# A two-layer block on eight cores: the first pass over the weights in another order, and the later subtiles walking their weights back and forth

## The chip, the cores and the metric

One Trainium2 chip, eight cores. Each core has its own sequences and runs the same program on them; nothing is exchanged. The metric is the device time of the slowest core, in microseconds. Engines: TensorE (PE, matrix products into PSUM), VectorE (DVE), ScalarE (ACT), GpSimd (POOL) and SyncE (SP, which here only issues DMAs).

## The reference

The block has two halves, each with a residual and a layer norm. x is (16, 2048, 1024), so a core has 2 sequences of 2048 rows.

```
q, k, v = split(x @ w_qkv); q = elu(q)+1; k = elu(k)+1      # 16 heads of 64
run_kv_f, run_ks_f = decay scans over time of k*v and k     # decay a = sigmoid(alpha)
run_kv_s, run_ks_s = the same                               # decay b = sigmoid(beta)
out_f = q*run_kv_f / max(sum_d(q*run_ks_f), 1e-6)           # out_s likewise
attn  = concat(out_f, out_s) @ w_out                        # 2048 -> 1024
x = layernorm(x + attn)
h = silu(x @ wg.T) * (x @ wu.T)                             # 1024 -> 3072, int weights / 127
x = layernorm(x + h @ wd.T)                                 # 3072 -> 1024
```

The q, k, v and output weights arrive in f32; gate, up and down weights as int32.

## The kernel before

**Tiling.** A sequence is cut into 4 subtiles of 512 rows, 8 subtiles (sg 0 to 7) in all. The products of one subtile: k, q and v for four pairs of 128 columns (`k0 q0 v0` to `k3 q3 v3`, 16 matmuls each); a small product per pair and half that sums over heads (`den`); the output projection in two column halves w0 and w1 (8 steps of 8 matmuls each, four PSUM banks); gate and up in 24 units g0 to g23 (8 matmuls for gate, 8 for up); and the down projection n0, n1. In the code's indices, U is a unit and M a chunk of two units.

**Order.** Every engine runs a written list of tokens. `steps` (L93) walks them: a prologue list (`PE_PRO`, `ACT_PRO`, `DVE_PRO`), a cycle list for each subtile, and an end list. A cycle holds w and g of its own subtile, n of the one before, and k, q, v and den of the next, mixed so that VectorE's scans (eight a pair, `sk` and `sv`, L1030) run beside the units. The prologue computes q, k, v and the scans of subtile 0; cycle 0 is the first cycle, in which subtile 1 takes its turn in q, k, v.

**The first pass over the weights.** The weights come from HBM in their wide types once (q, k, v and output) or a few times (gate, up, down), are narrowed to bf16 and stored in HBM scratch, from which later subtiles load them. The q, k, v tiles (12 of 1 MB, `cq0` to `cq11`) and the output tiles (8 of 1 MB, `cwp0` to `cwo7`) are staged in three f32 buffers that lie in `hbuf` (L391) and cast by ScalarE (L897). SyncE issues both, the store of a cast tile and then the staging of the tile three further on (`fill_a`, L454). The output tiles go to `ring`, six slots of one step each, shared with later output and down tiles. The int32 tiles go through four buffers `pst`, cast by GpSimd (L631).

**Waits around the change.** A cast of q, k, v tile i overwrites `wq_buf` slot i mod 3, so it waits until the product that read the slot has run and tile i-3 is stored (L906, L907). Output tiles 3 to 7 wait likewise for ring slots (L912, L913). The first attention residual (`z`, L1103) waits for the last step of its projection half; w1 waits for the z that frees its banks. Then `nma`, `sqa` (variance, L958), `y` (L1123), transposes of y on TensorE (`ty`), their copies by ScalarE (`ey`, L921), and g0. For a later subtile, `load_wq` (L496), `load_gu` (L503) and `load_ring` (L522) load every tile again, on SyncE in the order of TensorE's list. GpSimd issues the loads of x with a cast (L625) and the stores of the output (L657).

## Time and profile before

| | us |
|---|---|
| timed runs | 1717.73, 1718.02, 1724.51 (median 1718.02) |
| span of the profiled execution, slowest core | 1722.8 |
| its own time: it is not listed apart; the timed run nearest above its span | 1724.51 |
| spans of the eight cores | 1708.9 to 1722.8 |
| TensorE busy | 1607.4 (93%) |
| VectorE, ScalarE, GpSimd busy | 987.2, 725.7, 330.8 |
| mean granted TensorE clock, core 0 | 0.976 |
| DMA moved | 374.95 MB, mean 218 GB/s |

A busy time is a sum over the whole span; 93% says nothing of where the other 7% lie. The page's second part cuts the span in 40 slices, and a query can cut it finer. A wait row names who released the engine last; an idle time in brackets behind an instruction is the gap in front of it.

### The profile page before, as it was taken

The page shows a single profiled execution, that of the slowest core. Times are in us where ns is not written, and L with a number is a line of the kernel's source. Part 1 is how long each engine was busy: PE and PEld are TensorE (multiplying, and loading weights), DVE is VectorE, ACT ScalarE, POOL GpSimd, SP SyncE. Part 2 cuts the span into 40 slices and gives each one's busy share as a digit, 9 for nine tenths or more (in the row PEclk, how much of TensorE's full clock was granted, in tenths as well). Part 3 has the DMA queues.
Part 4 walks back from the last instruction along what each step waited for, and adds up shares of the span by engine and source line. Part 5 has one row for each costly group of instructions (what it writes and reads, how often), then busy time and mean ns, then how long its engine had stood idle before and what let it go on. Part 6 is the DMA issues. An engine that isn't in the chain of part 4 may idle for free.

```text
span 1722.8 us, 24013 instructions; the slowest of 8 cores (1708.9 to 1722.8 us)
## 1 busy us (share of the span) xinstructions
PE 1607.4 (93%) x7247; PEld 725.9 (42%) x7394; DVE 987.2 (57%) x1170; ACT 725.7 (42%) x823; POOL 330.8 (19%) x284
## 2 busy tenths in 40 slices
PE   5675699899999999999999999999999999999998
PEld 2232344344444444444444444444444444444443
DVE  3964777366774687466764657545864556612212
ACT  3662556134551265423561355421664245611412
POOL 0003164253442522242310411001100000000000
PEclk9888899899999999999999999999999999999999
DMA  8979699787997979878886968756655645354931
GB/s 246 258 223 300 208 241 285 253 239 234 282 280 241 268 241 261 249 239 279 238 238 198 267 193 248 207 183 198 208 153 179 168 149 183 123 159 124 288 126 49
DMA packets 173999, 374.95 MB, mean 218 GB/s; under 512 B 68403, under 2 KB 68404, under 8 KB 173876
## 3 DMA queue, kind: packets, MB, share of 16 engines
q1 hardware_dynamic: 165812, 351.40, 67.7%
q0 software_dynamic: 8064, 22.02, 4.9%
q8 instruction: 64, 1.05, 0.2%
q14 instruction: 59, 0.48, 0.1%
HBM read 320.93 MB, written 46.14 MB: 213 GB/s over the span
## 4 chain that ended last, share of the span: by engine, by line
PE 78%; DMA 8%; ACT 5%; issue 3%; SPq 3%; DVE 2%; POOL 1%; another core or an unknown queue 0%; ACTq 0%; DVEq 0%; POOLq 0%
PE C_ps L723 16%; PE D_ps L723 15%; PE A_ps L691 10%; PE D_ps L832 7%; PE C_ps L832 7%; PE C_ps L808 6%; PE D_ps L808 6%; PE B_ps L691 5%; DMA pst<-wu 3%; ACT junk L958 1%; SPq L490 1%; DMA wo_s<-ring 1%; DMA xy<-x 1%; PE B_ps L768 1%; ACT L995 1%
## 5 line engine op out<-in xcount | busy, mean ns | idle before, releaser
L723 PE MATMUL C_ps<-y1T,wg_buf 128*128 128x512 bf16 x1510 | 362.6, 381 | 11.1 <-ACT sgb L995 9.8
L723 PE MATMUL D_ps<-y1T,wu_buf 128*128 128x512 bf16 x1501 | 361.8, 381 | 3.8 <-POOL wu_buf L631 2.0
L1132 DVE TENSOR_TENSOR hbuf<-D_ps,sgb 128x512 bf16<-128x512 f32 x192 | 130.4, 682 | 202.0 <-PE D_ps L723 113.4
L995 ACT ACTIVATE sgb<-C_ps,cv_sb 128x512 bf16<-128x512 f32 x192 | 129.1, 687 | 250.6 <-PE C_ps L723 229.7
L723 PEld LDWEIGHTS C_ps<-y1T,wg_buf 128*128 128x128 bf16 x1536 | 149.9, 98 | 196.0 <-issue 19.6
L723 PEld LDWEIGHTS D_ps<-y1T,wu_buf 128*128 128x128 bf16 x1536 | 150.9, 98 | 185.5 <-issue 6.2
L958 ACT ACTIVATE junk<-work,stat 128x1024 bf16<-128x1024 f32 x60 | 68.8, 1147 | 362.2 <-DVE stat L1117 229.1
L691 PE MATMUL A_ps<-xT,wq_buf 128*128 128x512 bf16 x880 | 201.7, 379 | 0.8
L631 POOL CAST wu_buf<-pst 128x1024 bf16<-128x1024 int32 x96 | 131.7, 1394 | 332.2 <-PE D_ps L723 288.4
L832 PE MATMUL C_ps<-ring,hbuf 128*128 128x512 bf16 x609 | 183.3, 381 | 4.3 <-DMA ring<-wd_s 3.5
L832 PE MATMUL D_ps<-ring,hbuf 128*128 128x512 bf16 x614 | 184.3, 381 | 0.5
L631 POOL CAST ring<-pst 128x1024 bf16<-128x1024 int32 x96 | 122.1, 1277 | 275.9 <-PE D_ps L808 162.8
L808 PE MATMUL C_ps<-ring,concat 128*128 128x512 bf16 x471 | 145.0, 388 | 20.7 <-DVE work L1103 15.6
L808 PE MATMUL D_ps<-ring,concat 128*128 128x512 bf16 x470 | 143.7, 386 | 1.1 <-DVE hbuf L1132 0.5
L1030 DVE TENSOR_TENSOR_SCAN runs<-dcols_sb,states_sb,kphi 128x512 f32<-128x512 f32 x96 | 130.8, 1413 | 4.4 <-DVE kphi L1044 4.4
L691 PEld LDWEIGHTS A_ps<-xT,wq_buf 128*128 128x128 bf16 x896 | 87.7, 98 | 105.6 <-issue 0.2
L1030 DVE TENSOR_TENSOR_SCAN runs<-dcols_sb,states_sb,kvb 128x512 f32<-128x512 f32 x96 | 125.6, 1360 | 4.1 <-DVE kvb L1055 4.1
L1088 DVE SCALAR_TENSOR_TENSOR concat<-denc,runs 128x1024 bf16<-128x1024 f32 x64 | 80.6, 1264 | 64.7 <-ACT denc L947 64.7
L995 ACT ACT_TABLE_LOAD x73 | 93.7, 1283 | 35.1 <-PE C_ps L723 33.8
L944 ACT ACTIVATE denc<-B_ps,cv_sb 128x1024 f32<-128x1024 f32 x64 | 71.3, 1114 | 82.8 <-PE B_ps L768 78.2
L657 POOL DMA_DIRECT2D out<-work x28 | 19.0, 683 | 445.3 <-DVE work L1183 443.1
L691 PE MATMUL B_ps<-xT,wq_buf 128*128 128x512 bf16 x438 | 100.6, 379 | 0.5
(138 smaller groups left out, 1522.9 us busy)
## 6 DMA issues: line engine op xcount, KB each, us to landing
pst<-wu SPq DMA_DIRECT2D x96, 512.0 KB, 7.9
pst<-wd SPq DMA_DIRECT2D x96, 512.0 KB, 5.4
wq_buf<-wq_s SPq DMA_DIRECT2D x84, 512.0 KB, 5.4
wg_buf<-wg_s SPq DMA_DIRECT2D x80, 512.0 KB, 4.9
ring<-wo_s SPq DMA_DIRECT2D x112, 256.0 KB, 3.2
wu_buf<-wu_s SPq DMA_DIRECT2D x48, 512.0 KB, 5.0
ring<-wd_s SPq DMA_DIRECT2D x72, 256.0 KB, 3.1
pst<-wg SPq DMA_DIRECT2D x32, 512.0 KB, 7.5
```

The costliest lines, as they stand in the source:

```text
L631: g.tensor_copy(dst, pst[:, n % 4 * 1024:n % 4 * 1024 + 1024]).then_inc(g_cast, 1)
L657: g.dma_start(out=out_d[sq, r0:r0 + 128, :], in_=work[:, c * DM:(c + 1) * DM]).then_inc(s_out, 16)
L691: m = t.matmul(ps[:, sub * 512:sub * 512 + 512], wq_buf[:, woff + ki * 128:woff + (ki + 1) * 128], x_t(sg)[:, ki * ST:(ki + 1) * ST], star ...
L723: m = t.matmul(ps[:, U % 2 * 512:U % 2 * 512 + 512], wbuf[:, woff + ki * 128:woff + (ki + 1) * 128], y1T[:, ki * ST:(ki + 1) * ST], start= ...
L808: m = t.matmul(w_bank(sg, h2, c), concat[:, kt * ST + c * 128: kt * ST + (c + 1) * 128], ring[:, (n % NR) * 1024 + dec * 512: (n % NR) * 1 ...
L832: m = t.matmul(n_bank(sg, a, c), hbuf[:, kt * ST + c * 128: kt * ST + (c + 1) * 128], ring[:, (n % NR) * 1024 + half * 512: (n % NR) * 102 ...
L944: s.activation(denc[b][:], B_ps[:], AF.Ln, bias=cvap("tiny")).then_inc(a_ln, 1)
L958: s.activation(junk[:], work[:, c * DM:(c + 1) * DM], AF.Square, bias=stat[:, so + 8 + c:so + 9 + c], accum_out=stat[:, so + 12 + c:so + 1 ...
L995: s.activation(sgb[U % 4][:], C_ps[:, U % 2 * 512:U % 2 * 512 + 512], AF.Silu, scale=cvap("inv127")).then_inc(a_sil, 1)
L1030: v.tensor_tensor_scan(dst[:, dec * 512:(dec + 1) * 512], dcols_sb[:, dec * 8 + j:dec * 8 + j + 1] .broadcast_to([128, 512]), src[:, jj * ...
L1088: v.scalar_tensor_tensor(concat.ap().rearrange("p (d e t) -> p d e t", d=2, e=NJ)[:, :, 2 * a + b, :], two(denc[b].ap()), INV_EPS, two(kv_ ...
L1132: v.tensor_tensor(hbuf[:, a * ST:(a + 1) * ST], D_ps[:, U % 2 * 512:U % 2 * 512 + 512], sgb[U % 4][:], OP.mult).then_inc(v_h, 1)
```

## The change

- **Staging.** The 12 + 8 f32 tiles form one list `ASEQ`. Five staging buffers instead of three: three in `hbuf`, two in `work` (free once x of subtile 0 is cast to bf16). SyncE now only stages; the 20 stores are issued by GpSimd (`store_a`). The loads of x for subtile 0 are issued by ScalarE. The five small constants come behind the first staged tile on SyncE.
- **Homes.** Each of the eight output chunks of the first pass has its own place: three in `ring`, two in `xy[2]`, one in `sgb`, two in `y1T`. No cast waits for a ring slot. The second half's chunks are taken in the order 7, 6, 5, 4. The three in `ring` stay there for subtile 1.
- **Order.** Cycle 0 gets lists of its own. k0 of subtile 1 and its two ScalarE reads (`ek0@1`) move into the prologue; the first two projection steps come before `den3.1`; the rest of cycle 0 is written anew.
- **Back and forth.** Odd subtiles take q, k, v pairs and gate and up chunks in descending order, so that the last pair and the last three chunks of one subtile are the first of the next and are not loaded again. Which tiles are cast again and when they are stored (`gu_last`) changes with it.

```diff
+PE_PRO = ("k0 q0 v0 k1 den0.0 den0.1 q1 v1 k2 den1.0 den1.1 q2 v2 k3 den2.0 den2.1 "
+          "tx0 tx1 tx2 tx3 q3 v3 k0@1 den3.0 wp0.1 den3.1 wp2.5")
+PE_C0 = ("wp6.7 v0 q0 wy0.3 den0.0 wy4.5 den0.1 wy6.7 k1 v1 ty0 ty1 ty2 ty3 q1 "
...
+ACT_PRO = ("c0 c1 ek0 c2 c3 eq0 c4 rc0.0 rc0.1 ek1 c5 c6 eq1 c7 rc1.0 rc1.1 ek2 "
+           "c8 c9 eq2 c10 rc2.0 rc2.1 ek3 c11 ex0 ex1 ex2 ex3 eq3 c12 c13 "
+           "rc3.0 rc3.1 ek0@1 c14 c15 c16 c17 c18 c19")
+ACT_C0 = ("eq0 rc0.0 rc0.1 sqa0 sqa1 ek1 ey0 ey1 ey2 ey3 eq1 "
...
+DVE_C0 = ("kphi0 sk0.0 sk0.1 z0.0 z0.1 z0.2 z0.3 kv0 sv0.0 sv0.1 qphi0 dr0.0 dr0.1 "
+          "stc0 nu0.0 nu0.1 of0.0 of0.1 z1.0 z1.1 nma0 z1.2 z1.3 nma1 y0 y1 "
...
+def pair_of(sg, a):
+    return a if sg % 2 == 0 else NPR - 1 - a
...
+def chunk_of(M):
+    sg, i = divmod(M, NCK)
+    return i if sg % 2 == 0 else NCK - 1 - i
...
+W0_CHUNK = (0, 1, 2, 3, 7, 6, 5, 4)
+ASEQ = [("q", i) for i in range(12)] + [("w", i) for i in range(8)]
+A_NO = {item: k for k, item in enumerate(ASEQ)}
+A_SLOT = [k % 5 if k < 18 else k - 18 for k in range(20)]
+A_BEFORE = [max([m for m in range(k) if A_SLOT[m] == A_SLOT[k]], default=None)
+            for k in range(20)]
...
+A_WORK = max(k for k in range(20) if A_SLOT[k] > 2)
...
+def ring_kept(n):
+    return n < W_STEPS + NR
...
+def gu_last(kind, m):
+    if kind == "g":
+        return 1 if m < 9 else 2
+    return 2 if 3 <= m < 6 or m >= 9 else 3
...
+def gu_kept(M):
+    return M >= NCK and M % NCK < 3
...
+    def ast(k):
+        t = A_SLOT[k]
+        if t < 3:
+            return hbuf[:, t * 4096:t * 4096 + 4096].bitcast(F32)
+        return work[:, (t - 3) * 2048:(t - 3) * 2048 + 2048]
+    def wo_home(a):
+        if a < 3:
+            return ring[:, a * 2048:a * 2048 + 2048]
+        if a < 5:
+            return xy[2][:, (a - 3) * 2048:(a - 3) * 2048 + 2048]
+        if a == 5:
+            return sgb[:]
+        return y1T[:, (a - 6) * 2048:(a - 6) * 2048 + 2048]
...
+        def stage_a(k):
+            if A_BEFORE[k] is not None:
+                s.wait_ge(a_cast, A_BEFORE[k] + 1)
+            elif A_SLOT[k] > 2:
+                s.wait_ge(v_x0, 2 * (A_SLOT[k] - 2))
+            kind, i = ASEQ[k]
             for half in range(2):
-                src = (wq_in[i][:, half * 1024:half * 1024 + 1024] if i < 12
-                       else wo_in[2 * (i - 12) + half])
-                s.dma_start(out=ast(i)[:, half * 1024:half * 1024 + 1024],
-                            in_=src).then_inc(s_ast[i % 3], 16)
+                src = (wq_in[i][:, half * 1024:half * 1024 + 1024]
+                       if kind == "q" else wo_in[2 * W0_CHUNK[i] + half])
+                s.dma_start(out=ast(k)[:, half * 1024:half * 1024 + 1024],
...
-        def fill_a(i):
-
-            s.wait_ge(a_cast, i + 1)
-            if i < 12:
-                t = i % 3
-                s.dma_start(out=wq_s[i],
-                            in_=wq_buf[:, t * 2048:(t + 1) * 2048]).then_inc(
-                                st_wq[i], 16)
-            else:
-                n = 2 * (i - 12)
-                s.dma_start(
-                    out=wo_s[n:n + 2].rearrange("s p f -> p s f"),
-                    in_=ring[:, n % NR * 1024:(n % NR + 2) * 1024].rearrange(
-                        "p (s f) -> p s f", s=2)).then_inc(st_wo[n // 2], 16)
-            if i + 3 < 20:
-                stage_a(i + 3)
         def fill_p(n):
...
+            if idx % NPR == 0:
+                return
+            i = 3 * pair_of(*divmod(idx, NPR)) + t
             s.wait_ge(st_wq[i], 16)
+            if idx == NPR + 1:
+                s.wait_ge(st_wq[3 * (NPR - 1) + t], 16)
...
+            if gu_kept(M):
+                return
...
-        for c in range(NCH):
-            s.dma_start(out=work[:, c * DM:(c + 1) * DM],
-                        in_=x_in[0, c * 128:c * 128 + 128, :]).then_inc(
-                            s_x0[c], 16)
-        stage_a(1)
-        stage_a(2)
-        for i in range(9):
...
+        for dst, src in ((ident_sb, ident_in), (cv_sb, cv_in), (ab_sb, ab_in),
+                         (ones1_sb, ones1_in), (bones_sb, bones_in)):
+            s.dma_start(out=dst[:], in_=src).then_inc(s_const, 16)
+        for k in range(1, 20):
+            stage_a(k)
         for n in range(4):
             stage_p(n)
-        for i in range(14, 18):
-            fill_a(i)
-        load_gu(0)
-        load_gu(1)
-        for kind, sg, a, b in steps("", PE_CY, PE_END):
+        load_wq(NPR + 1, 0)
+        for kind, sg, a, b in steps("", PE_C0, PE_CY, PE_END):
...
                 if sg == 1 and kind == "q" and a == 0:
-                    load_gu(2)
+                    for M in range(3):
+                        load_gu(M)
...
+            if sg == 2:
+                g.wait_ge(p_ring, 10)
+                for i in (3, 4):
+                    g.wait_ge(st_wo[W0_CHUNK[i]], 16)
...
+        def store_a(k):
+            g.wait_ge(a_cast, k + 1)
+            kind, i = ASEQ[k]
+            if kind == "q":
+                g.dma_start(out=wq_s[i], in_=wq_slot(i % 3)).then_inc(
+                    st_wq[i], 16)
+            else:
+                g.dma_start(out=wo_s[W0_CHUNK[i]], in_=wo_home(i)).then_inc(
+                    st_wo[W0_CHUNK[i]], 16)
...
+        for i in range(6):
+            store_a(A_NO["q", i])
         g.wait_ge(v_q, 2)
         cast_x(1)
-        for M in range(3):
-            cast_gu(M)
+        for i in range(6, 12):
+            store_a(A_NO["q", i])
+        for i in (6, 7, 5):
+            store_a(A_NO["w", i])
+        cast_gu(0)
+        for i in (3, 4):
+            store_a(A_NO["w", i])
+        cast_gu(1)
+        for i in range(3):
+            store_a(A_NO["w", i])
+        cast_gu(2)
         for sg in range(NSG):
...
+        for c in range(NCH):
+            s.dma_start(out=work[:, c * DM:(c + 1) * DM],
+                        in_=x_in[0, c * 128:c * 128 + 128, :]).then_inc(
+                            s_x0[c], 16)
...
-            if kind == "cq":
-                pr, t = divmod(a, 3)
-                if pr:
-                    s.wait_ge((p_k, p_q, p_v)[t], pr)
-                    s.wait_ge(st_wq[a - 3], 16)
-                cast(a, wq_buf[:, t * 2048:(t + 1) * 2048])
-            elif kind == "cwp" or (kind == "cwo" and sg == 0):
-                n0 = 2 * a
-                if n0 >= NR:
-                    s.wait_ge(p_ring, n0 + 2 - NR)
-                    s.wait_ge(st_wo[a - 3], 16)
-                cast(12 + a, ring[:, n0 % NR * 1024:(n0 % NR + 2) * 1024])
+            if kind == "c":
+                what, i = ASEQ[a]
+                if what == "w":
+                    dst = wo_home(i)
+                    if i >= 6:
+                        for used in (p_k, p_q, p_v):
+                            s.wait_ge(used, NPR)
+                else:
+                    pr, t = divmod(i, 3)
+                    dst = wq_slot(t)
+                    if pr:
+                        s.wait_ge((p_k, p_q, p_v)[t], pr)
+                        s.wait_ge(st_wq[i - 3], 16)
+                s.wait_ge(s_ast[A_SLOT[a]], 32 * A_USES[a])
+                s.activation(dst, ast(a), AF.Copy).then_inc(a_cast, 1)
             elif kind == "ex":
...
+                        v.wait_ge(a_cast, A_WORK + 1)
...
+                        if h2 == 1 and sg == 0:
+                            kt = dec * NJ + 6 - 2 * (j // 2) + j % 2
```

ScalarE, end of the prologue and begin of cycle 0. `ring<-hbuf` are casts of output tiles; `ebuf<-A_ps`, `kphi<-A_ps` after the denc rows are `ek0` of subtile 1. Before:

```order
L897 ACTIVATE ring<-hbuf 128x2048 x2
L944 ACTIVATE denc<-B_ps,cv_sb 128x1024
L947 ACTIVATE denc<-denc 128x1024
L944 ACTIVATE denc<-B_ps,cv_sb 128x1024
L947 ACTIVATE denc<-denc 128x1024
L897 ACTIVATE ring<-hbuf 128x2048 x4
L929 ACTIVATE ebuf<-A_ps 128x1024
L932 ACTIVATE kphi<-A_ps 128x1024
L897 ACTIVATE ring<-hbuf 128x2048 x2
L958 ACTIVATE junk,stat<-work,stat 128x1024 x2
```

The same place now:

```order
L1025 ACTIVATE ring<-work 128x2048
L1058 ACTIVATE denc<-B_ps,cv_sb 128x1024
L1061 ACTIVATE denc<-denc 128x1024
L1058 ACTIVATE denc<-B_ps,cv_sb 128x1024
L1061 ACTIVATE denc<-denc 128x1024
L1043 ACTIVATE ebuf<-A_ps 128x1024
L1046 ACTIVATE kphi<-A_ps 128x1024
L1025 ACTIVATE ring<-work 128x2048
L1025 ACTIVATE xy<-hbuf 128x2048 x2
L1025 ACTIVATE sgb<-hbuf 128x2048
L1025 ACTIVATE y1T<-hbuf 128x2048 x2
L1050 ACTIVATE ebuf<-A_ps 128x1024
```

The two reads of subtile 1's first k stand ahead of six casts, where four of them stood ahead of it; `eq0` (the last row) stands behind all eight.

GpSimd, from the program's start. `xy<-x` is x of subtile 1; the casts are gate and up chunks 0 to 2. Before:

```order
L625 DMA xy<-x 128x1024 x4
L631 CAST wg_buf<-pst 128x1024 x2
L631 CAST wu_buf<-pst 128x1024 x2
L631 CAST wg_buf<-pst 128x1024 x2
L631 CAST wu_buf<-pst 128x1024 x2
```

Now:

```order
L749 DMA wq_s<-wq_buf 128x2048 x6
L709 DMA xy<-x 128x1024 x4
L749 DMA wq_s<-wq_buf 128x2048 x6
L752 DMA wo_s<-y1T 128x2048 x2
L752 DMA wo_s<-sgb 128x2048
L715 CAST wg_buf<-pst 128x1024 x2
L715 CAST wu_buf<-pst 128x1024 x2
L752 DMA wo_s<-xy 128x2048 x2
L715 CAST wg_buf<-pst 128x1024 x2
L715 CAST wu_buf<-pst 128x1024 x2
```

Six stores of q, k, v tiles stand ahead of the loads of x, six behind, and the first casts stand behind three stores of output tiles.

## Rows read from the trace of the kernel before

**Rows 1.** which engines are busy: the page's 40 slices of 43 us each
```profile
PE   5675699899999999999999999999999999999998
...
DMA  8979699787997979878886968756655645354931
```

**Rows 2.** stretches: us, busy time of engines with counts, clock, DMA share, GB/s
```profile
25.00:50.00 25.00, 16.34 (x61) 6.34 (x60) 16.68 (x16) 15.25 (x13) 0.00 (x0) 0.89 0.98 288
100.00:125.00 25.00, 19.15 (x87) 8.52 (x88) 14.33 (x14) 17.32 (x13) 0.00 (x0) 0.86 0.66 216
125.00:150.00 25.00, 9.67 (x45) 4.21 (x43) 6.41 (x6) 5.65 (x4) 4.16 (x4) 0.80 1.00 293
225.00:250.00 25.00, 24.89 (x116) 11.35 (x116) 21.42 (x18) 9.16 (x11) 17.73 (x13) 1.00 1.00 251
275.00:300.00 25.00, 24.16 (x111) 10.85 (x112) 18.91 (x19) 17.89 (x18) 9.53 (x8) 1.00 1.01 271
340.00:540.00 200.00, 197.94 (x903) 89.88 (x921) 135.16 (x150) 86.87 (x100) 75.94 (x62) 1.00 0.87 257
```

**Rows 3.** what TensorE waited for in 0:420: total us, times, longest
```profile
PE C_ps L808 <- DVE work L1103: 15.6, 1, 15.6
...
PE B_ps L768 <- POOL wu_buf L631: 6.3, 1, 6.3
...
PE C_ps L808 <- DMA ring<-wo_s: 4.5, 1, 4.5
```

**Rows 4.** VectorE in order of time: start us, us, operation, idle before
```profile
73.67 1.22 DVE L1044 SCALAR_TENSOR_TENSOR kphi<-ebuf,kphi 128x1024 f32<-128x1024 f32 x1
...
94.21 1.22 DVE L1044 SCALAR_TENSOR_TENSOR kphi<-ebuf,kphi 128x1024 f32<-128x1024 f32 x1
...
114.69 2.35 DVE L1088 SCALAR_TENSOR_TENSOR concat<-denc,runs 128x1024 bf16<-128x1024 f32 x2
143.35 1.23 DVE L1044 SCALAR_TENSOR_TENSOR kphi<-ebuf,kphi 128x1024 f32<-128x1024 f32 x1 [26.31 <-ACT kphi L932]
144.82 4.81 DVE L1030 TENSOR_TENSOR_SCAN runs<-dcols_sb,states_sb,kphi 128x512 f32<-128x512 f32 x4 [0.24 <-DVE kphi L1044]
```

**Rows 5.** ScalarE in order of time
```profile
71.12 3.71 ACT L897 ACTIVATE wq_buf<-hbuf 128x2048 bf16<-128x2048 f32 x2
77.03 1.02 ACT L936 ACTIVATE ebuf<-A_ps 128x1024 f32<-128x1024 f32 x1 [2.20 <-PE A_ps L691]
...
139.51 1.91 ACT L897 ACTIVATE ring<-hbuf 128x2048 bf16<-128x2048 f32 x1 [15.03 <-DMA hbuf<-wo]
...
168.34 1.15 ACT L958 ACTIVATE junk<-work,stat 128x1024 bf16<-128x1024 f32 x1 [10.36 <-DVE stat L1117]
...
184.80 1.92 ACT L921 ACTIVATE y1T<-D_ps 128x1024 bf16<-128x1024 bf16 x2
```

**Rows 6.** TensorE in order of time
```profile
165.62 0.59 PE L808 MATMUL D_ps<-ring,concat 128*128 128x512 bf16 x2
...
194.57 1.89 PE L723 MATMUL C_ps<-y1T,wg_buf 128*128 128x512 bf16 x8
...
313.53 3.62 PE L691 MATMUL A_ps<-xT,wq_buf 128*128 128x512 bf16 x16
316.99 0.59 PE L808 MATMUL C_ps<-ring,concat 128*128 128x512 bf16 x2
...
332.05 1.01 PE L808 MATMUL C_ps<-ring,concat 128*128 128x512 bf16 x2 [4.54 <-DMA ring<-wo_s]
...
338.40 1.89 PE L691 MATMUL B_ps<-xT,wq_buf 128*128 128x512 bf16 x8
```

**Rows 7.** GpSimd in order of time
```profile
60.91 2.27 POOL L625 DMA_DIRECT2D xy<-x  x4 [60.22 <-DVE qb L1065]
```

**Rows 8.** time to landing of GpSimd's loads of x, then its stores of the output
```profile
DMA to landing us min/median/max: 8.0/14.7/19.7
...
DMA to landing us min/median/max: 3.7/9.3/17.4
```

222 lines of the change are left out of this document (113 added, 109 removed), and 5 rows, old and new, of the table DVE_C0.

## The prediction

> **What bounds the kernel now.** I read the page's slices first. TensorE stands at 9 tenths from slice 9 on, below that only in the first eight or so [rows 1]; in the long stretch from 340 us it is busy 197.94 of 200 us at full clock [rows 2]. So nothing after 340 us can be worth much, and a change to the first 340 us can be worth the idle time there. The stretches tell what is short in it: TensorE works 9.67 of 25 us at 125 to 150 while the DMA engines are full, and at 100 to 125 the DMA engines stand at 0.66 [rows 2]. Work for the queues is missing where it could have been done, and piles up behind.
>
> The waits say whom TensorE blames: 15.6 us for VectorE's z, 6.3 us near g1, 4.5 us for an output tile [rows 3]. The first is the largest, so I followed it back. VectorE is free at 117.0 (114.69 + 2.35) and stands idle for 26.31 us until ScalarE has read subtile 1's first k [rows 4]. ScalarE was late because it stood in a cast waiting 15.03 us for a staged output tile, and the read is behind that cast in its list [rows 5]. That is the one large stall: an in-order engine held by a transfer that its next work doesn't need.
>
> Before 117 the limit is VectorE: pair 2 begins at 73.67, pair 3 at 94.21, so a pair takes 20.5 us and is nearly gapless [rows 4]. Faster staging buys nothing there.
>
> So I cut the first 340 us at four marks: P = 117.0, VectorE done with subtile 0; W = 166, TensorE done with w1 (last row 165.62); G = 194.6, g0; E = 313.5, the last unit [rows 6].
>
> **P: the prologue.** The start gains and loses: x goes out in parallel on ScalarE, but the constants now queue behind a 1 MB tile. I take 0, bounds -3 and +3, since VectorE's own list is unchanged and each side moves at most a transfer or two (3 MB at the 288 GB/s of 25 to 50 us are 10 us [rows 2]).
> The stores are the risk. q, k, v tile 9 may be cast only when tile 6 is stored. Now that store stands on GpSimd behind the four loads of x. These are issued when VectorE has done the second q, at 60.91 [rows 7], and in this trace their landings take 8.0 to 19.7 us; plain stores from the same queue take 3.7 to 17.4, median 9.3 [rows 8]. Two loads' worth of queueing in front: 61 + 19.7 = 81, and a store behind them 3.7 more, 85. The two casts of tiles 8 and 9 ran at 71.12, over at 74.8, and the read of q2 followed at 77.03 [rows 5]. With tile 9 cast at 85 to 87 the read begins at 87, ten late; VectorE, which has no slack, stands for it. If x lands earlier because SyncE's queue is thinner by the stores, it is less. Bounds 0 and 15; I take 7. The other casts have 18 us or more between a store and its use, as a pair takes 20.5 us, and only a landing at the upper end of the rows is late. P moves from 117 to 124.
>
> The Trainium skill (DMA: Bandwidth & Descriptors, Anatomy of one DMA — SWDGE (gpsimd) path) gives about 2.0 us plus the bytes over 436 GB/s for such a transfer. The trace disagrees: 9.3 us median for a 512 KB store where that fit would give an estimate of 3.2. By that fit nothing would be late.
>
> **P to W.** Before 48.6 us (165.6 - 117.0). Now `ek0@1` stands right behind rc3.1, and VectorE goes on at once with kphi0 and four scans (1.23 + 4.81, some 6.2 with gaps [rows 4]): the 26.31 us are gone. What is late next is the projection. Full-clock price: 16 matmuls take 316.99 - 313.53 = 3.46 us [rows 6]. Steps 0 to 3 are done by P; steps 4 to 7 need the third and fourth output tile. Behind ek0@1 come two casts of 1.9 (ready P + 3), then 32 matmuls, 7 us: P + 10, with something for low clock. z0 runs beside v0 and q0 (7), then wy0.3 (7): P + 24. VectorE meanwhile does kv0 and four scans (6), and waits for q0's reads, which stand behind all eight output casts. The last two tiles are staged only after casts 15 and 16, at P + 3 and P + 5, and need 1 MB each, 4 us at the 272 GB/s worked out below, plus some 4 of latency and of stores beside them: P + 10 and P + 14; ScalarE is through at P + 16, qphi0 done P + 19, the den products at P + 21 to 22. So TensorE and VectorE meet, neither far ahead. Then wy4.5, wy6.7 and two den: 7.8. W = P + 32. Bounds 29 and 42, the latter if the two tiles land 10 us late as the 15.03 us wait shows is possible [rows 5]. Saved: 48.6 - 32 = 16.6.
>
> **W to G.** Before 194.6 - 165.6 = 29.0. In it ScalarE's squares begin at 168.34 and the last copy of y ends at 186.7 [rows 5], since q0's reads, den and `of` stand in between, and then k1, v1 and q1 are mostly still to do. Now that pair is finished before z1. z1 and its sums 2.7, two squares with their Ln and Exp 3.4 each, y1 1.5, its transposes 1.9, while k1 and v1 run beside: 12.9; then q1, 3.46. ScalarE: ek1 and four copies after the squares, 9.4 + 1.9 + 3.8 = 15.1. G = W + 16.5. Bounds 15 and 20. Saved 12.5.
> G falls to 124 + 32 + 16.5 = 172.5, from 194.6: 22.1 earlier.
>
> **G to E.** 118.9 us before (313.5 - 194.6). TensorE's list of units is the same. The 6.3 us near g1 stay: the den there needs pair 1's scans, and the kphi that starts them stands as far ahead of g0 as before. The supply can fall short. Every gate and up chunk is 2.1 MB of int32, and four buffers pace it. To the end of E the DMA engines must still move, from P + 3 on: 2 staged tiles (2.1 MB), 8 output stores (4.2), 12 chunks (25.2), x (3.1), 9 tiles of q, k, v (4.7), rest 1: 40.3 MB. The mean of the full stretches 125, 225 and 275 is (293 + 251 + 271)/3 = 272 GB/s [rows 2]: 148 us, to 275, and with some 11 us for the transposes of x that SyncE issues in a block, 286. The last chunk is wanted four products of 8 matmuls, 6.9 us, before E, at 284 by the sum so far. That is even; before, the same count held 4 MB of gate stores more and five chunk loads for subtile 1, which are now later or gone. I take 118.9 again, bounds -6 (the waits go) and +15 (all at 251 GB/s: 40.3 MB take 12.5 us more, to 298.5, 14.5 behind 284). E = 291.4, still 22.1 earlier.
>
> **Behind E.** Before, SyncE came late to the output tile for step 22, TensorE waited 4.54 us, and the next 16 matmuls took 338.40 - 332.05 = 6.35 instead of 3.46 at the lower clock [rows 6]. Subtile 1's first three chunks are now kept, so SyncE has nothing between: 4.5 + 2.9 = 7.4 saved, bounds 0 and 8.
> Later subtiles: by the program's loops 84 loads of q, k, v tiles become 63, 128 bf16 loads of gate and up 90, and 224 int32 tiles 216, all of 0.52 MB: 67 transfers, 35 MB fewer, beside a TensorE that is busy 99% [rows 2]. I cost them at nothing, since TensorE's products hide these loads before and after. In subtile 1 more gate chunks are cast than before and DMA is at 0.87 already: I put +2 at most against -2 for small waits that go. Sum 0.
>
> Sum: 22.1 + 7.4 = 29.5 us. Against the profiled execution (span 1722.8, run 1724.5) that is 1695; against the median of the runs, 1718.0, it is 1688.5. I say 1688.
>
> **Rivals.**
> - Prompt stores: GpSimd's stores land as fast as the fastest row, 3.7 us, and x as fast as its own, 8.0 (by 70): tile 6 is stored at 74 and nothing shifts P. For it: SyncE's queue is thinner by the stores. Against it: the medians 9.3 and 14.7 [rows 8]. 7 us less: 1681. The Trainium skill's fit, named above, would have it so.
> - Supply: the units start early and starve. For it: the even count above, and only four int32 buffers. Against: the queues are empty for a third of 100 to 125, which deeper staging can fill [rows 2]. At 251 GB/s throughout, 15 of the 29.5 are given back: 1703.
> - ScalarE is held by a staged tile once more, now ahead of q0's read, which stands behind eight casts. For it: the 15.03 us at 139.51 [rows 5]. Against: six of the eight are staged early, with five buffers. If the whole wait comes back between P and W, 1688.5 + 15 = 1704.
> - Slow software queue (the slower side): in the prologue the cast of a tile waits for the store of the tile three before it, and the pair waits for the cast. A pair's 20.5 us leave some 18 for a store. If stores through GpSimd took S, the three pairs behind the first would each grow by S - 18. The gain outside the prologue is 29.5 + 7 = 36.5, so it decides from S = 30 (three times 12.2). At S = 35, twice the longest row of 17.4 [rows 8], they grow by 51, and the time is 1718 - 36.5 + 51 = 1732. The Trainium skill speaks for it: VectorE in a two-port mode keeps GpSimd from writing descriptors (SBUF — State Buffer, A bandwidth-pool intuition that's wrong). No row here shows a store kept that long.
>
> **How the numbers follow.** Forecast 0.52, prompt stores 0.20, supply 0.16, ScalarE held 0.07, slow queue 0.05. A change under 0.5% (8.6 us: 1709.4 to 1726.6) can't be told from none. The forecast's own range by its bounds (P -10 to +11, W -3 to +10, the others half) is 1674 to 1706; the range that holds 8 in 10 with supply is 1670 to 1711. Faster takes the forecast, prompt stores and two thirds of supply and of the held ScalarE (0.15), which lie 5 us inside the bound: 0.87, of which 0.01 goes to same for the forecast's own tail. So 0.86, 0.09 and 0.05.
>
> **What would show it.** In the changed profile: VectorE's 26 us gap gone, kphi of subtile 1 right behind the last of3 (right), or a new gap of some 7 us in front of the third q (qphi2), released by ScalarE (the store of tile 6). If that gap is absent the prompt stores hold. g0 near 172; the last unit near 291, with waits on the casts of the last chunks if supply was short. No wait at the seventh output step of subtile 1. DMA share at 100 to 125 above 0.66. Some 35 MB fewer in the whole. Wrong would be: g0 later than 185, or a stretch of 200 us behind 340 with less than 196 us of TensorE.

## The result, and the profile after

The changed kernel takes 1700.60 us, median of five runs; the kernel before, timed beside it, 1718.02. The ratio is 0.9885, 95% interval 0.9864 to 0.9905: 1.15% faster, about 20 us. (In two of the five runs, 1714.96 and 1807.94, one die ran at a lower clock, and they are out of the ratio; the other three lie between 1698.10 and 1700.60.) The forecast was 1688, a gain of 30, so the direction and the range held, and about a third of the gain didn't come (by the medians, 17.4 us came).

The cores of one execution differ by some 15 us in span, and the slowest is another one each time, so stages are compared here as means over the eight cores, read core by core from the same instructions. P to E are the marks of the prediction; k0 is the first product of all, V the first v product of cycle 1 (`v0`, right behind its output steps), and F the first product of cycle 2.

| mean of 8 cores, us | k0 | P | W | G | E | V | F | span |
|---|---|---|---|---|---|---|---|---|
| before | 21.6 | 115.6 | 164.9 | 193.7 | 309.6 | 336.2 | 517.1 | 1715.4 |
| after | 25.9 | 118.1 | 151.2 | 168.8 | 285.6 | 302.8 | 490.8 | 1690.1 |
| stage before | | 94.0 | 49.3 | 28.8 | 115.9 | 26.6 | 180.9 | 1198.3 |
| stage after | | 92.2 | 33.0 | 17.7 | 116.7 | 17.3 | 188.0 | 1199.3 |

(W is the end of w1 here, the prediction's 165.6.) The span fell by 25.3 us: P is 2.5 later, then 16.3, 11.1 and 9.3 are saved in P to W, W to G and E to V, G to E costs 0.8, cycle 1 costs 7.1, and the rest 1.0. At V the kernel is 33.4 us ahead, at F 26.3.

The page after, slowest core (4), its 40 slices of 42.5 us:

```profile
PE   4678799999989999999999999999999999999998
...
DMA  8959696698977898598855964357742645245931
```

The third and fourth slices read 7 and 8 where they read 7 and 5 before [rows 1]. The new row also has an 8 in its twelfth slice, at 467 to 510 us, where the old one reads 9. The stretches of the same core are finer (columns as in rows 2):

```profile
25.00:50.00 25.00, 19.39 (x72) 7.80 (x73) 14.11 (x17) 10.48 (x9) 1.60 (x3) 0.93 0.98 287
100.00:125.00 25.00, 20.93 (x87) 8.88 (x88) 23.90 (x23) 19.88 (x17) 0.00 (x0) 0.92 0.36 109
125.00:150.00 25.00, 22.57 (x104) 10.17 (x105) 19.74 (x21) 9.30 (x7) 7.08 (x9) 1.00 0.99 295
...
275.00:300.00 25.00, 24.11 (x111) 10.83 (x113) 7.43 (x9) 9.96 (x11) 0.24 (x1) 1.00 0.32 109
340.00:540.00 200.00, 191.38 (x865) 86.29 (x882) 128.61 (x140) 83.94 (x97) 78.59 (x65) 0.99 0.83 243
```

At 125 to 150 TensorE is busy 22.57 us, where it was 9.67, and VectorE 19.74 where it was 6.41 [rows 2]. That is the repaired hole. But the long stretch holds 191.38 us of TensorE instead of 197.94: 6.6 us were lost where the kernel was full before.

TensorE's waits in 0:420 (total us, times, longest):

```profile
PE B_ps L875 <- DVE denr L1188: 10.7, 2, 8.3
...
PE C_ps L917 <- ACT ring L1025: 2.8, 1, 2.8
```

The 15.6 us for z and the 4.5 for an output tile [rows 3] are no longer in the answer. The 8.3 us for `denr`, the input of a den product, are not new: they are the 6.3 us near g1 of [rows 3] under their right name. That row names a cast of `wu_buf` because the first of the two matmuls is missing from core 0's record, so that the wait seems to end later; a den product reads no `wu_buf`. In six of the eight cores of the kernel before, both matmuls are there and the wait for the same product is put down to `denr`, 5.7 to 5.9 us. Core 4, before:

```profile
208.98 1.01 PE L768 MATMUL B_ps<-denr,bones_sb 128*128 128x512 bf16 x2 [5.73 <-DVE denr L1072]
```

In the mean over the cores this wait is 5.9 us before and 7.2 after.

VectorE (start us, us, operation, idle before): the read of subtile 1's first k follows the last concat without a gap, where 26.31 us stood [rows 4].

```profile
84.70 1.23 DVE L1181 SCALAR_TENSOR_TENSOR qb<-ebuf,qb 128x1024 f32<-128x1024 f32 x1 [0.24 <-ACT qb L1053]
...
117.61 2.36 DVE L1204 SCALAR_TENSOR_TENSOR concat<-denc,runs 128x1024 bf16<-128x1024 f32 x2
119.88 1.22 DVE L1160 SCALAR_TENSOR_TENSOR kphi<-ebuf,kphi 128x1024 f32<-128x1024 f32 x1
...
134.82 7.67 DVE L1146 TENSOR_TENSOR_SCAN runs<-dcols_sb,states_sb,kvb 128x512 f32<-128x512 f32 x4 [0.17 <-DVE kvb L1171]
```

ScalarE: the constants' first user, a cast held by a store, the read of k, and the last two output tiles. Answering [rows 5], the 15.03 us wait for a staged tile is now 3.38 and 2.31, behind the read instead of ahead of it:

```profile
16.82 1.28 ACT L1001 ACT_TABLE_LOAD   x1 [16.82 <-DMA bones_sb<-bones]
...
80.86 1.91 ACT L1025 ACTIVATE wq_buf<-work 128x2048 bf16<-128x2048 f32 x1 [3.07 <-DMA wq_s<-wq_buf]
...
118.16 1.02 ACT L1046 ACTIVATE kphi<-A_ps 128x1024 f32<-128x1024 f32 x1
...
129.75 1.91 ACT L1025 ACTIVATE y1T<-hbuf 128x2048 bf16<-128x2048 f32 x1 [3.38 <-DMA hbuf<-wo]
133.97 1.91 ACT L1025 ACTIVATE y1T<-hbuf 128x2048 bf16<-128x2048 f32 x1 [2.31 <-DMA hbuf<-wo]
```

TensorE, answering [rows 6]: g0, the wait for den, k0 of cycle 1 and v0 of cycle 1.

```profile
171.31 1.89 PE L830 MATMUL C_ps<-y1T,wg_buf 128*128 128x512 bf16 x8
...
186.71 1.01 PE L875 MATMUL B_ps<-denr,bones_sb 128*128 128x512 bf16 x2 [8.33 <-DVE denr L1188]
187.94 3.19 PE L830 MATMUL C_ps<-y1T,wg_buf 128*128 128x512 bf16 x7 [0.22 <-issue]
...
289.83 3.62 PE L796 MATMUL A_ps<-xT,wq_buf 128*128 128x512 bf16 x16
...
307.10 3.19 PE L796 MATMUL B_ps<-xT,wq_buf 128*128 128x512 bf16 x13
```

The output steps of subtile 1 run from 293.28 to 307 with no stall. The wait at 186.71 costs more than its 8.33 us: the next seven gate matmuls took 3.19 us, where eight take 1.89.

DMA moved 338.23 MB, 36.7 fewer than before; 35 were counted.

### The profile page after: what moved, and what is told of

It is laid out like the page before. It is cut to its first block, busy times and chain, and to the rows that moved or that the text cites. A ratio compares the mean times of both kernels' runs of the same rounds, so it can differ in the third digit from the quotient of the medians.

```text
span 1698.3 us, 23611 instructions; the slowest of 8 cores (1682.7 to 1698.3 us)
## 1 busy us (share of the span) xinstructions
PE 1599.8 (94%) x7247; PEld 723.7 (43%) x7394; DVE 991.3 (58%) x1170; ACT 725.1 (43%) x823; POOL 333.1 (20%) x296
## 2 busy tenths in 40 slices
DMA packets 162461, 338.23 MB, mean 199 GB/s; under 512 B 67235, under 2 KB 67236, under 8 KB 162340
## 4 chain that ended last, share of the span: by engine, by line
PE 74%; DMA 8%; ACT 5%; DVE 4%; issue 4%; SPq 3%; POOL 1%; another core or an unknown queue 1%; ACTq 0%; DVEq 0%; POOLq 0%
PE C_ps L830 16%; PE D_ps L830 15%; PE A_ps L796 9%; PE C_ps L917 6%; PE D_ps L917 6%; PE C_ps L940 6%; PE D_ps L940 6%; PE B_ps L796 5%; DMA pst<-wu 4%; DVE runs L1146 2%; SPq L579 2%; ACT junk L1072 1%; DMA ring<-wd_s 1%; PE B_ps L875 1%; ACT L1111 1%
## 5 line engine op out<-in xcount | busy, mean ns | idle before, releaser
L715 POOL CAST wu_buf<-pst 128x1024 bf16<-128x1024 int32 x72 | 103.1, 1449 | 161.2 <-PE D_ps L830 123.1
L917 PE MATMUL C_ps<-ring,concat 128*128 128x512 bf16 x432 | 130.0, 381 | 3.3 <-ACT ring L1025 2.8
L1146 DVE TENSOR_TENSOR_SCAN runs<-dcols_sb,states_sb,kvb 128x512 f32<-128x512 f32 x96 | 129.5, 1401 | 4.8 <-DVE kvb L1171 4.8
L917 PE MATMUL D_ps<-ring,concat 128*128 128x512 bf16 x432 | 130.0, 381 | 0.9 <-DVE hbuf L1250 0.5
```

Source lines behind the costliest of these rows:

```text
L715: g.tensor_copy(dst, pst[:, n % 4 * 1024:n % 4 * 1024 + 1024]).then_inc(g_cast, 1)
L917: m = t.matmul(w_bank(sg, h2, c), concat[:, kt * ST + c * 128: kt * ST + (c + 1) * 128], ring_tile(n)[:, dec * 512:dec * 512 + 512], start ...
L1146: v.tensor_tensor_scan(dst[:, dec * 512:(dec + 1) * 512], dcols_sb[:, dec * 8 + j:dec * 8 + j + 1] .broadcast_to([128, 512]), src[:, jj * ...
```

## The experiments

Two questions were open. Where did cycle 1 lose 7.1 us? And why is P late by only 2.5 when two terms were feared, the constants at the start and the store of tile 6? Cycle 1's waits after, in 340:520, core 4:

```profile
PE D_ps L830 <- POOL wu_buf L715: 4.0, 1, 4.0
PE C_ps L830 <- POOL wg_buf L715: 2.5, 1, 2.5
```

TensorE waits for casts of gate and up chunks, and the caster waits for int32 tiles. GpSimd, and SyncE just before it, core 4:

```profile
481.33 1.04 POOL L715 CAST wg_buf<-pst 128x1024 bf16<-128x1024 int32 x1 [8.36 <-DMA pst<-wg]
```
```profile
465.87 8.16 SPq L569 DMA_TRANSPOSE xT<-xy  x4
474.19 0.94 SPq L557 DMA_DIRECT2D pst<-wg  x2
```

Two theories fit these rows. *Supply*: in subtile 1 nine gate chunks are cast again from int32 (`gu_last` gives 1 for them) where the old schedule cast four; up chunks are nine instead of twelve, as the first three are kept. The DMAs from V to F, core 4, before and after:

```profile
DMA packets 21585, 46.43 MB, mean 257 GB/s; under 512 B 9898, under 2 KB 9898, under 8 KB 21569
pst<-wg SPq DMA_DIRECT2D x6, 512.0 KB, 5.8
```
```profile
DMA packets 22118, 48.37 MB, mean 255 GB/s; under 512 B 9969, under 2 KB 9969, under 8 KB 22103
pst<-wg SPq DMA_DIRECT2D x18, 512.0 KB, 7.4
```

Gate tiles to cast are 18 instead of 6, and with the up and down tiles GpSimd has 60 casts there instead of 52. *Transposes*: SyncE spends 8.16 us issuing the transposes of x and so asks for the tiles late. Of the last four kernels below the first is a control, and the other three are built on it.

**Constants first (e1_const).**

```diff
-        stage_a(0)
         for dst, src in ((ident_sb, ident_in), (cv_sb, cv_in), (ab_sb, ab_in),
                          (ones1_sb, ones1_in), (bones_sb, bones_in)):
             s.dma_start(out=dst[:], in_=src).then_inc(s_const, 16)
+        stage_a(0)
```

> The changed kernel with one move: SyncE issues the five small constants ahead of the first staged 1 MB tile instead of behind it. In the changed kernel ScalarE begins at 16.82 us (5.30 before) and the first product of q, k, v at 26.86 (22.30 before). Theory (late constants): ScalarE begins again near 5 us and the first k product near 22 (21 to 23); VectorE finishes subtile 0 at 115 to 117 instead of 120.0, everything behind moves up by 3 to 5 us, and the span is 3 to 5 us shorter than the changed kernel's 1698.3. Rival (the x loads now share the engines with the staged tiles, and x itself is late): constants land early but the first k product stays at 25 to 27 us, and the time stays.

Ratio to before 0.9884 [0.9859, 0.9909], as for the changed kernel. k0 came at 21.8 as in the kernel before, 4.1 us earlier than in the changed one, but P stood at 117.9: nothing of it arrived. (The mean span is 3.7 us shorter, but 2.5 of that lie in cycle 1, which the edit doesn't touch.) ScalarE still waited till about 12 us for its constants; x is issued on its own queue at the same time. Core 1 shows where the 4.1 us went. ScalarE, then VectorE:

```profile
11.90 1.28 ACT L1001 ACT_TABLE_LOAD   x1 [11.90 <-DMA bones_sb<-bones]
...
80.26 1.91 ACT L1025 ACTIVATE wq_buf<-work 128x2048 bf16<-128x2048 f32 x1 [10.13 <-DMA wq_s<-wq_buf]
```
```profile
84.09 1.23 DVE L1181 SCALAR_TENSOR_TENSOR qb<-ebuf,qb 128x1024 f32<-128x1024 f32 x1 [7.30 <-ACT qb L1053]
```

The cast of tile 9 waits 10.13 us for the store of tile 6, and the third q is read 7.30 us late: the stall that the prediction priced at 7, in the place it named. The three stores that GpSimd issues there at 60.1 to 70.7 took this long to land:

```profile
DMA to landing us min/median/max: 13.4/20.0/22.0
```

In the changed kernel, core 4, the twelve q, k, v stores took 7.5, 9.2 and 13.6 us (shortest, median, longest). Over the eight cores ScalarE's wait is 3.0 to 10.1 us here, 1.3 to 5.8 in the changed kernel, where VectorE's gap is 0 to 3.0 us (on core 4, above, 0.24), 0.8 in the mean. A start 4.3 us late hides part of the stall, but not the same part in each execution: in c0 and c7 below, whose prologue is the changed kernel's, the gap is 2.7 and 3.3 us in the mean, and in e1 4.0.

**Three gate chunks fewer in subtile 1 (e2_glast).** Chunks 0 to 2 are stored after subtile 0 and loaded as bf16 from then on.

```diff
-        return 1 if m < 9 else 2
+        return 0 if m < 3 else 1 if m < 9 else 2
```

> The changed kernel with one number: gate chunks 0 to 2 are cast from int32 for the last time in subtile 0 and stored there, so that in subtile 1, where they come last, they are loaded as bf16 (6 casts and 3 stores fewer in subtile 1, 3 stores more in subtile 0). In the changed kernel TensorE waits 2.5 and 4.0 us for the casts of the last chunk of subtile 1, and its gain on the kernel before falls from 31.3 us (first v product of cycle 1) to 22.9 (first k product of cycle 2). Theory (the chunk supply of subtile 1 is the new limit): both waits go, the first k product of cycle 2 comes near 488 to 490 instead of 496.5, the span is 6 to 8 us shorter. Rival (the transposes of x, which SyncE issues in one block of 8 us ahead of the last tiles, are the cause, not the number of bytes): the last tiles are up tiles and still late; at most 2 to 3 us come back. Second rival (the stores only move the shortage into subtile 0): the last unit of subtile 0 comes later than 289.8 us.

0.9852 [0.9833, 0.9870]. Cycle 1 took 183.5 us instead of 188.0, and the mean span fell by 3.8 us where 6 to 8 were expected. The last wait is on a bf16 load now (core 7, 340:500):

```profile
PE C_ps L830 <- DMA wg_buf<-wg_s: 4.3, 2, 3.4
```

**Gate and up forward again, nothing kept, the old schedule of casts (e3_forward).**

```diff
-    sg, i = divmod(M, NCK)
-    return i if sg % 2 == 0 else NCK - 1 - i
+    return M % NCK
...
-        return 1 if m < 9 else 2
-    return 2 if 3 <= m < 6 or m >= 9 else 3
+        return 1 if m % 3 == 2 else 0
+    return 2 + m % 3
...
-    return M >= NCK and M % NCK < 3
+    return False
```

> The changed kernel without the back and forth of the gate and up chunks: ascending in every subtile, none kept, and the casts divided over the subtiles as in the kernel before (16 gate and 48 up chunks cast instead of 24 and 36). The q, k, v pairs still walk back and forth, the rest of the first pass is the changed one. If keeping three chunks is what frees SyncE at the begin of cycle 1, the wait at the seventh output step comes back (4 to 8 us, first v product of cycle 1 at 311 to 315 instead of 307.1). If the new schedule of casts is what starves the end of cycle 1, its waits of 6.5 us go. Both together: time within 3 us of the changed kernel. Rival (the walk was worth the whole difference behind the first pass): 8 us or more slower. Rival (the walk costs more than it gives): 4 us or more faster.

0.9872 [0.9851, 0.9893]. Cycle 1 is back at the value before, and as there on every core: 180.9 to 181.0 us, which is what it takes when no wait grows. But E to V is 21.1 instead of 17.3, because the wait at the output steps returned (core 5, 280:500):

```profile
PE C_ps L916 <- DMA ring<-wo_s: 5.7, 1, 5.7
```

So keeping three chunks is worth 3.8 us and the order and division of casts that came with it cost 7.1.

**One token moved in the kernel before (e4_before_ek0).** ScalarE's read of subtile 1's first k goes ahead of one cast.

```diff
-           "cwp1 rc3.0 rc3.1 cwp2 cwp3 cwp4 cwp5")
-ACT_CY = ("ek0 cwo6 cwo7 sqa0 eq0 sqa1 ...
+           "cwp1 rc3.0 rc3.1 cwp2 cwp3 cwp4")
+ACT_CY = ("ek0 cwo5 cwo6 cwo7 sqa0 eq0 sqa1 ...
```

> The kernel before with one token moved: ScalarE reads subtile 1's first k ahead of the sixth output cast (cwp5), for whose tile it waited 15.03 us, instead of behind it. Theory (an in-order engine held by a transfer was the large stall): VectorE's kphi comes at 129 to 131 us instead of 143.35, z0 at 131 to 137 instead of 149.6, w1 begins then, and is held inside by the sixth to eighth output tile; g0 comes 5 to 10 us earlier than 194.6 and the time falls by as much. Rival (the queues are full there and the supply of output tiles sets w1's end whatever the order): z0 earlier, w1's end at 163 or later, the time within 3 us of before; then homes and deeper staging, not the token, brought the gain of the change.

0.9949 [0.9931, 0.9967], or 8.8 us. P to W fell from 49.3 to 37.9, by 11.4 us, and W to G took back 2.4: 9.0 us net up to g0, as the ratio says. (That the mean span fell by 11.4 too is chance: P came 2.4 us earlier, in a part that the edit doesn't touch.) VectorE and ScalarE of core 7:

```profile
126.76 1.43 DVE L1044 SCALAR_TENSOR_TENSOR kphi<-ebuf,kphi 128x1024 f32<-128x1024 f32 x1 [12.30 <-ACT kphi L932]
```
```profile
125.64 1.02 ACT L932 ACTIVATE kphi<-A_ps 128x1024 f32<-128x1024 f32 x1
135.53 1.91 ACT L897 ACTIVATE ring<-hbuf 128x2048 bf16<-128x2048 f32 x1 [8.88 <-DMA hbuf<-wo]
```

The wait for the staged tile is still there, 8.88 us, but nothing that VectorE needs stands behind it. The gap on VectorE went from 26.31 us [rows 4] to 12.30.

**Plain copies in the place of the transposes (c0_copies, control).** The same bytes are moved with no transposition, on SyncE's queue as before. What follows is computed from untransposed data, so this kernel and the three built on it don't compute the block; they tell times only.

```diff
-                        "p (j f) -> p j f", j=NJ),
-                    transpose=True).then_inc(s_xt, 16)
+                        "p (j f) -> p j f", j=NJ)).then_inc(s_xt, 16)
```

The second transposition, with `s_yt`, is changed likewise.

> Control for the next three. The changed kernel without the transposition of x (subtiles 2 to 7) and of y (subtiles 1 to 7): the 52 DMAs stay in their places and move the same bytes between the same buffers, as plain copies in runs of 256 bytes, so what follows is computed from untransposed data. All timing up to the first of them, near 257 us, should be that of the changed kernel within the spread over cores: first k product 25.9, subtile 0's scans done 118.1, g0 168.8 (means over the cores). Theory (the block of transposes has no part in subtile 1's shortage): cycle 1 from its first v to the next first k product stays at 186 to 190 us. Rival (it has): it falls to 184 or less, or, if copies in short runs are slower than transposes, rises over 190.

0.9869 [0.9849, 0.9889], mean span 1690.5 against the changed kernel's 1690.1. Cycle 1 took 189.4 us, with the same kind of waits (core 3, 340:520):

```profile
PE D_ps L828 <- POOL wu_buf L713: 7.9, 3, 4.8
PE C_ps L828 <- POOL wg_buf L713: 1.9, 1, 1.9
```

The transposes have no part in the loss of cycle 1: that theory fell. The equal spans are partly chance: P is 2.4 us later than in the changed kernel, in code that is the same, and what lies behind F is 2.5 shorter (1196.8 for 1199.3). The next three kernels are built on this control and compared with it.

**Constants first and tile 6 stored ahead of x (c5_store6).** Beside e1's edit:

```diff
-        for i in range(6):
+        for i in range(7):
             store_a(A_NO["q", i])
         g.wait_ge(v_q, 2)
         cast_x(1)
-        for i in range(6, 12):
+        for i in range(7, 12):
```

> The control (x and y copied, not transposed) with the constants ahead of the first staged tile (as e1_const) and, new, GpSimd's store of q, k, v tile 6 ahead of the four loads of x instead of behind them. In e1_const the start came 4.1 us earlier (mean over the cores) and subtile 0's end only 0.2 us, and ScalarE waited up to 10.1 us, once, for a store before the cast of tile 9. Theory (the store of tile 6 behind the loads of x is the hidden second limit of the prologue): that wait falls under 1 us, and VectorE finishes subtile 0 at 114 on the mean instead of 117.9; g0 follows by 3 to 4 us against e1_const's 168.5. Rival (any store through GpSimd is late there): the wait stays for tile 6 or moves to tile 7's store, and at most 1 us is won.

0.9842 [0.9822, 0.9861], mean span 1685.2. P came at 113.6: 4.3 earlier than in e1, 6.9 earlier than in the control (120.5), and g0 4.9 and the mean span 5.3 earlier than there. Against e1 g0 is 4.0 earlier but the span only 1.2 shorter, as e1's cycle 1 was shorter by 3.5. ScalarE still waits 4.6 to 8.0 us for a store, but for tile 7's, behind the two reads that VectorE needs. ScalarE and VectorE of its slowest core, 3:

```profile
77.41 1.02 ACT L1048 ACTIVATE ebuf<-A_ps 128x1024 f32<-128x1024 f32 x1 [2.36 <-PE A_ps L794]
78.33 1.02 ACT L1051 ACTIVATE qb<-A_ps 128x1024 f32<-128x1024 f32 x1
84.37 1.91 ACT L1023 ACTIVATE wq_buf<-hbuf 128x2048 bf16<-128x2048 f32 x1 [5.02 <-DMA wq_s<-wq_buf]
```
```profile
79.83 1.20 DVE L1179 SCALAR_TENSOR_TENSOR qb<-ebuf,qb 128x1024 f32<-128x1024 f32 x1
```

A wait of the same length costs nothing where the next engine's work is ahead of it.

**The den products of pair 1 two units later (c7_order).**

```diff
-         "g0 g1 den1.0 g2 den1.1 g3 k2 g4 g5 v2 g6 g7 q2 g8 g9 g10 den2.0 "
+         "g0 g1 g2 g3 den1.0 k2 den1.1 g4 g5 v2 g6 g7 q2 g8 g9 g10 den2.0 "
...
-          "s0 s1 rc1.0 s2 rc1.1 s3 ek2 s4 s5 s6 s7 eq2 s8 s9 s10 rc2.0 ek3 "
+          "s0 s1 s2 s3 rc1.0 rc1.1 ek2 s4 s5 s6 s7 eq2 s8 s9 s10 rc2.0 ek3 "
...
-          "kphi1 sk1.0 sk1.1 kv1 sv1.0 sv1.1 h0 qphi1 dr1.0 h1 dr1.1 stc1 nu1.0 "
-          "nu1.1 h2 of1.0 h3 of1.1 h4 kphi2 sk2.0 h5 sk2.1 kv2 sv2.0 h6 sv2.1 "
+          "kphi1 sk1.0 sk1.1 kv1 h0 sv1.0 h1 sv1.1 qphi1 dr1.0 h2 dr1.1 h3 stc1 nu1.0 "
+          "nu1.1 of1.0 of1.1 h4 kphi2 sk2.0 h5 sk2.1 kv2 sv2.0 h6 sv2.1 "
```

> The control (x and y copied, not transposed) with the begin of the units in cycle 0 in another order: four units g0 to g3 ahead of den1.0 instead of two, den1.1 behind k2, and VectorE's h0 and h1 inside the scans of pair 1. In the changed kernel TensorE waits 8.3 us for den1.0's operand and then runs below full clock for some us. Theory (a wait that work at hand can fill): this wait falls to 3 us or less and the stretch from g0 to the first k product of cycle 1 falls from 116.7 us to 110 to 112 on the mean. Rival (VectorE is the bound there, so that h0 and h1 only push den1.0 back; or the chunk supply, even with the demand, takes the gain at subtile 0's end): 115 us or more.

0.9815 [0.9796, 0.9833]. G to E fell from the control's 117.6 to 110.7 us, mean span from 1690.5 to 1683.3. The den wait of the control and of this kernel, 150:300, core 3 of each:

```profile
PE B_ps L873 <- DVE denr L1186: 8.6, 1, 8.6
```
```profile
PE B_ps L873 <- DVE denr L1186: 2.1, 1, 2.1
```

6.5 us less wait, and in the mean over the cores 5.8 (from 8.5 to 2.7). That is most of the 6.9 us; no more was needed than to let VectorE finish before TensorE asks.

**All of it (c8_all).** c5 and c7 together, and `gu_last` with six gate chunks fewer in subtile 1 (`return 0 if m < 6 else 1 if m < 9 else 2`).

> The control (x and y copied, not transposed) with all of these: constants first, store of tile 6 ahead of x, the new begin of the units, and six gate chunks (0 to 5) narrowed for good in subtile 0 instead of none. Three such chunks (e2_glast) took cycle 1 from 188.0 to 183.5 us (first v product to the next first k product, mean over the cores); the kernel before had 180.9. Theory (supply of bytes and casts in subtile 1): with six 180.9 to 182. If each stretch keeps its own gain: 4 us in the prologue, 5 in the units, 6 to 7 in cycle 1, 14 to 17 us below the control in the mean span. Rival (the supply of chunks in subtile 0 is even with the demand, so an earlier start and six more stores are lost at subtile 0's end): first k product of cycle 1 no earlier than 280, and 8 us or less below the control.

0.9763 [0.9736, 0.9789], 1677.54 us: the shortest time here, though of a kernel that doesn't compute the block. Mean span 1670.4, 20.1 below the control and more than the 14 to 17 expected, against the 5.3 and 7.2 that c5 and c7 bring alone and the 6.8 by which cycle 1 shortened (189.4 to 182.6): 19.3, so the parts add up. One wait is left in cycle 1 (core 2, 280:500):

```profile
PE C_ps L828 <- DMA wg_buf<-wg_s: 4.2, 1, 4.2
```

The same edits with the transpositions weren't run. The control equals the changed kernel to 0.4 us of mean span, so I expect nearly the same there, less the 2.5 us behind F, but that isn't shown.

| mean of 8 cores, us | k0 | P | P to W | W to G | G to E | E to V | V to F | span |
|---|---|---|---|---|---|---|---|---|
| after | 25.9 | 118.1 | 33.0 | 17.7 | 116.7 | 17.3 | 188.0 | 1690.1 |
| e1_const | 21.8 | 117.9 | 33.4 | 17.3 | 115.5 | 17.3 | 185.5 | 1686.4 |
| e2_glast | 26.2 | 118.3 | 33.4 | 16.4 | 117.2 | 17.3 | 183.5 | 1686.3 |
| e3_forward | 26.0 | 118.2 | 33.7 | 17.1 | 117.0 | 21.1 | 180.9 | 1687.1 |
| e4_before_ek0 | 21.2 | 113.2 | 37.9 | 31.2 | 116.6 | 26.5 | 181.0 | 1704.0 |
| c0_copies | 26.0 | 120.5 | 32.7 | 16.2 | 117.6 | 17.3 | 189.4 | 1690.5 |
| c5_store6 | 22.1 | 113.6 | 33.6 | 17.3 | 116.5 | 17.3 | 189.0 | 1685.2 |
| c7_order | 26.1 | 120.3 | 32.4 | 17.5 | 110.7 | 17.3 | 188.2 | 1683.3 |
| c8_all | 21.8 | 113.6 | 33.1 | 16.9 | 111.4 | 17.3 | 182.6 | 1670.4 |

Two columns say how far they scatter. P is 118.1, 118.3, 118.2, 120.5 and 120.3 in five kernels that are alike up to there (after, e2, e3, c0, c7), and 115.6 and 113.2 in the kernel before and e4: 2.4 us, as much as the 2.5 between before and after. V to F is 188.0, 185.5, 189.4, 189.0 and 188.2 in five kernels with the same cycle 1: some 4 us in the mean, and 182.8 to 194.9 by core. The 180.9 to 181.0 of every core in the kernel before, e3 and e4 is far outside it. c8's 182.6 is below it too: three of its cores stand at 180.8 to 181.2, one at 188.2. e2's 183.5 is only 2.0 below e1 and suggests a gain rather than shows it.

What the kernels have to do from V to F, in GpSimd's casts and MB moved per core: before 52 and 46, after 60 and 48.3, e2 54 and 45.2, e3 52 and 45, c8 48 and 42.1. The casts of gate chunks order the times of the changed schedule, but the sums alone don't give them: e2 and c8 move fewer bytes than the kernel before and are still slower there. In the changed schedule all gate and up chunks that are cast there are the last nine, behind three that are kept; whether that is why wasn't tried.

## Why the prediction was right, and where it was wrong

**The hole from P to W: right.** 32 us forecast, 33.0 measured (33.9 on the slowest core); the gap is gone by the mechanism named, an in-order engine that no longer stands in a cast ahead of a read. e4 shows that the one token alone is worth 11.4 of the 16.3 in this stage; the other 4.9 came with the deeper staging, the homes and the new order, which were not taken apart.

**W to G: right in size.** 16.5 forecast, 17.4 on the slowest core. g0 at 172.5 forecast, 171.3 there. No kernel takes the new order of cycle 0 back by itself, so its 11.1 us rest on the forecast that they met; with the old order (e4) the stage stays long, 31.2.

**G to E: right in size.** Unchanged was said, and 118.5 of 118.9 came on the slowest core, E at 289.8 for 291.4. Within it "the 6.3 us near g1 stay" was right too, with its reason: the den product needs pair 1's scans, and the wait for it is 7.2 us in the mean after and 5.9 before, whatever the name in [rows 3]. What the prediction didn't see is that order could remove it: c7 is worth 6.9 us. The supply rival, which would have stretched this stage, did not come: 116.7 us in the mean against 115.9.

**Behind E: right in size, the mechanism in part.** 7.4 forecast, 7.6 measured on the slowest cores and 9.3 in the mean. The mechanism named, three chunks kept, carries 3.8 of the 9.3: e3 gives it up and the wait is back. The other 5.5 were not taken apart; the output tiles that stay in `ring` and the q, k, v tiles that stay are what else changed there.

Up to V the forecast is 29.5 us, and 31.3 came on the slowest cores, 33.4 in the mean.

**P: near, by two errors that cancel, and by luck.** The start was put at 0 with bounds of 3. It cost 4.3 us, outside them: the table load that begins ScalarE's work waited for the constants until 16.82 us instead of 5.30. I had counted transfers and not asked which small one everybody needs first. The store of tile 6 was put at 7. In the changed kernel VectorE lost only 0 to 3.0 to it, 0.8 in the mean. With the start mended (e1) the stall is there, up to 7.30 us and 4.0 in the mean, and with tile 6 moved as well (c5) P falls from 117.9 to 113.6. Both terms summed to 7, and 2.5 came in the mean, 3.0 on the slowest core; the same prologue in c0 and c7 gave 4.9 and 4.7, so the 2.5 are a lucky execution in part. The terms are not independent: a late start hides part of a late tile, and mending the start alone gave nothing. Mending the tile alone wasn't tried.

**Later subtiles: the step that failed.** I put 0, with "+2 at most" for the gate chunks cast again in subtile 1. Cycle 1 lost 7.1 us in the mean (8.4 on the slowest cores), and the sign that was named for wrong, a 200-us stretch behind 340 with under 196 us of TensorE, shows: 191.38. The reason given for 0, that TensorE's products hide these loads, is what failed: in cycle 1 they no longer did. The cause is the schedule of gate casts in that subtile: the old one brings 180.9 us back (e3), six gate chunks fewer 182.6 (c8), three fewer 183.5 (e2, within reach of the scatter), and the transposes do nothing (c0). I had the row for it, DMA at 0.87 in that stretch [rows 2], and the count, but priced the whole by megabytes saved over eight subtiles when from V to F the casts had grown from 52 to 60 and the bytes by 2 MB. Why c8 with six chunks fewer keeps 1.7 us over before is open; 0.9 of them are one core's, core 2, whose last wait is a load of a bf16 chunk.

**One more miss.** "DMA share at 100 to 125 above 0.66" was to be a sign. It fell to 0.36. SyncE, in order of time:

```profile
86.47 38.98 SPq L542 DMA_DIRECT2D hbuf<-wo  x10
125.49 1.14 SPq L557 DMA_DIRECT2D pst<-wg  x2
```

It issues the last five output tiles over 39 us, since each waits for the cast that frees its buffer, and the casts of the last ones wait for P; the first int32 tile stands behind them in its list and comes at 125.49. The five buffers moved the transfers forward, and the hole in the queues stayed, in another form: an in-order engine held by what its next work doesn't need, once more.

**The other rivals.** Prompt stores needed 3.7 us to land; the fastest in the changed kernel took 7.5, and e1 shows the stall. ScalarE held once more ahead of q0's read: 3.38 and 2.31 us came of the 15. The slow queue did not come: the stage from k0 to P is 92.2 us, 94.0 before.

**The sum.** 31.3 gained up to V and 8.4 lost in cycle 1 leave 22.9 at F and 24.5 us of span on the slowest cores. The medians of the runs differ by 17.4 and the ratio says 20. The kernel before was profiled in an execution of 1724.5 us, 6.5 above its median, and the changed one in one of 1699.93, 0.7 below its own: that is why spans show more. So of the 12.6 us between 1688 and 1700.6, cycle 1 explains 7 to 8, and the rest is of the size of this scatter between executions.

## What to carry to other kernels

When an in-order engine idles, look at what stands *behind* the stalled instruction in its list and who needs it; moving a read ahead of a cast that waits for a transfer gave some 9 us for one token. When a change spreads work over passes, price each pass by its own casts and bytes: the total fell by 37 MB while one pass got 8 casts and 2 MB more. Of two late things before one consumer, mending one alone can show nothing, so mend both before judging either. And before believing the engine that a wait row names, ask whether the waiting instruction reads anything of it, and look at another core: here a missing record turned a wait for `denr` into one for a cast.
